# Cross-attention maxima split after their transpose, and the output projection's rest taken by GpSimd

## The chip, the cores and the metric

The kernel runs on the eight cores of one Trainium2 chip, two cores per batch element. The metric is the device time in microseconds of the slowest core. A core has five engines with a queue each, worked off in order: TensorE (PE), VectorE (DVE), ScalarE (ACT), GpSimd (POOL) and SyncE (SP), which here only issues copies. Engines wait for each other by semaphores that are set by hand.

## The reference

One decoder layer in float32: causal self-attention, a strided cross-attention, and an expert FFN, each behind a layer norm and added to the input. What matters here is the cross-attention (1024 queries, 1024 keys, 16 heads of 32, a head sees every fourth key) and its output projection:

```python
scores = jnp.einsum('bhtd,bhsd->bhts', q, k) * SCALE
scores = jnp.where(hepos_mask, -jnp.inf, scores)
scores = jnp.where(key_padding_mask[:, None, None, :], -jnp.inf, scores)
attn = jax.nn.softmax(scores, axis=-1)
context = jnp.einsum('bhts,bhsd->bhtd', attn, v)
context = context.transpose(0, 2, 1, 3).reshape(B, T, D_MODEL)
return context @ Wo + bo
```

## The kernel before, in words

Nearly every float32 operand of TensorE is kept as two parts, a rounded one (`HI`, type fp32r) and the rest (`LO`, the value less its rounded part), and a product is made of three products of parts. Where a weight or an activation is split, ScalarE as a rule makes the rounded part and VectorE or GpSimd the rest.

Self-attention comes first (to about 147 us of the span), then the cross-attention stage (about 147 to 268 us), then the FFN. The cross-attention loop has 32 steps `k`, one per head and half of the queries; four steps are a group `n` with `j = k % 4`. Its work at step k:

- TensorE computes scores by query for head k+5 in two halves (`cross_scores`, line 490; the half's PSUM bank is free once VectorE has taken the maxima of head k+4), scores by key for head k (`scores_by_key`, line 510), and at some steps a transpose of maxima (`max_rows`, line 499), the sums (line 520, at j=1), the product with the values (line 532, at j=2), the queries of a later group (line 345, at j=3), the output projection of the first query block (`cross_output`, line 345, k = 21 to 24) and transposes of normalised rows (`transpose_z`, line 353).
- VectorE takes the maximum of each query's scores (`maxima`, line 1234, two instructions of 128x512 a head) and splits them in columns, 128x8 for a pair of heads (`split_maxima`, lines 1239 and 1241). TensorE transposes both parts at once, ScalarE copies the 16x128 result to `mx_rows` (line 1002), and one SyncE copy puts it into two rows of `q_st`, where the product by key subtracts the maxima. VectorE also inverts the sums (`invert`, lines 1247 to 1251), normalises the context (`normalise`, line 1259), makes the rest of the queries (line 1226), of `z` (line 1145), and of the output projection's weight `wo`, a quarter at a time (line 1155).
- ScalarE exponentiates head k's scores (line 997, two a head), and rounds what is to be split.
- GpSimd adds the two halves of the probabilities (`add_probs`, line 841), adds the bias to rows of `x` (`add_bias`, line 830), makes rests of the context (line 846) and of the FFN's first weight (line 851), and the layer norm's `rstd` and `shift` (lines 814 to 821).
- SyncE copies each head's queries to `q_st` (`stack_q`, lines 738 and 740, issued for head k+8) and each pair's maxima (`stack_max`, line 745).

Which step does what is written down in tables: `MAX_STEPS` (pair p at k = 2p-3), `WO_STEPS`, `W1_STEPS`, `XB_STEPS`, `CROSS_LN_STEPS`, `CONTEXT_STEPS`. PSUM banks 0 to 3 are handed out in turn by `Units.take`: TensorE waits on `free[bank]` of the unit that had the bank four units earlier.

In profile rows a tile has the name of its memory region: `wv` is `q_st`, `f_pt` holds `mx_rows`, `cp_sum` and `ctxn`, `zt` is `wo` or the context's parts, `f_v` the probabilities. A leading `f_` is the float32 view of a region.

## Time and profile before

| what | value |
|---|---|
| median of three runs | 390.95 us (390.5 to 391.08) |
| span of the slowest core in the profiled execution | 389.4 us (cores from 385.3) |
| TensorE / weight loads busy | 94% / 73% |
| VectorE busy, instructions | 72%, 485 |
| ScalarE, GpSimd busy | 43%, 32% |
| the chain that ended last | PE 74%, DVE 17%, ACT 2%, DMA 2%, POOL 1% |

The profiled execution has no separate time of its own: its span on the slowest core is 389.4 us, and 1.55 us lie between that and the median of the runs (390.95), which is taken here for what lies around a span. A profile row gives busy time and, behind it, the idle time of the engine just before such instructions with what ended it. The granted TensorE clock (PEclk) is a share of full speed: 1.00 is the 2.4 GHz level, 0.50 the 1.2 GHz level.

### The profile page before, as it was taken

The page shows a single profiled execution, that of the slowest core. Times are in us where ns is not written, and L with a number is a line of the kernel's source. Part 1 is how long each engine was busy: PE and PEld are TensorE (multiplying, and loading weights), DVE is VectorE, ACT ScalarE, POOL GpSimd, SP SyncE. Part 2 cuts the span into 40 slices and gives each one's busy share as a digit, 9 for nine tenths or more (in the row PEclk, how much of TensorE's full clock was granted, in tenths as well). Part 3 has the DMA queues.
Part 4 walks back from the last instruction along what each step waited for, and adds up shares of the span by engine and source line. Part 5 has one row for each costly group of instructions (what it writes and reads, how often), then busy time and mean ns, then how long its engine had stood idle before and what let it go on. Part 6 is the DMA issues. An engine that isn't in the chain of part 4 may idle for free.

```text
span 389.4 us, 5237 instructions; the slowest of 8 cores (385.3 to 389.4 us)
## 1 busy us (share of the span) xinstructions
PE 366.8 (94%) x1894; PEld 285.7 (73%) x1894; DVE 280.1 (72%) x485; ACT 165.9 (43%) x310; POOL 125.3 (32%) x133
## 2 busy tenths in 40 slices
PE   6999799999999998989959999999999999999995
PEld 6867688988888886746526567545888888887994
DVE  2789654574474568688998968954779996776845
ACT  2484214343234321354544542682524664455710
POOL 4229601200010033336746765521744310000061
PEclk9899999999999999969978999999999999999999
DMA  7950140420504750144212242005020000000013
GB/s 205 299 188 1 14 162 0 119 58 0 177 2 135 197 129 14 28 109 140 66 39 63 64 147 64 3 8 210 0 69 0 1 3 0 0 2 0 2 40 108
DMA packets 12138, 27.88 MB, mean 72 GB/s; under 512 B 1937, under 2 KB 5138, under 8 KB 10706
## 3 DMA queue, kind: packets, MB, share of 16 engines
q1 hardware_dynamic: 12034, 27.17, 24.1%
q0 software_dynamic: 80, 0.39, 0.3%
q8 instruction: 15, 0.25, 0.3%
q14 instruction: 9, 0.07, 0.1%
HBM read 19.04 MB, written 2.10 MB: 54 GB/s over the span
## 4 chain that ended last, share of the span: by engine, by line
PE 74%; DVE 17%; ACT 2%; issue 2%; DMA 2%; POOL 1%; SPq 0%; DVEq 0%; ACTq 0%; POOLq 0%
PE psum L345 43%; PE psum L567 11%; PE psum L459 5%; DVE cmx L1234 4%; PE psum L364 3%; PE psum L490 3%; PE psum L520 2%; PE psum L510 2%; PE psum L353 2%; DVE cmx_hl L1239 2%; DMA smalls<-in_smalls 2%; DVE zt L1155 1%; PE psum L532 1%; DVE cwq L1174 1%; DVE cmx_hl L1241 1%
## 5 line engine op out<-in xcount | busy, mean ns | idle before, releaser
L1234 DVE TENSOR_REDUCE cmx<-psum 128x2 f32<-128x512 f32 x64 | 41.9, 681 | 10.2 <-PE psum L490 9.6
L997 ACT ACTIVATE f_v<-psum 128x512 f32<-128x512 f32 x64 | 34.7, 595 | 28.4 <-PE psum L510 28.4
L1289 DVE SCALAR_TENSOR_TENSOR f_zt<-psum,smalls,f_v 128x512 f32<-128x512 f32 x64 | 43.3, 742 | 0.0
L841 POOL TENSOR_TENSOR f_pt<-f_v 128x512 f32<-128x512 f32 x24 | 31.1, 1305 | 33.5 <-PE psum L520 17.1
L490 PEld LDWEIGHTS psum<-keys,wv 97*128 97x128 f32 x128 | 23.9, 206 | 22.1 <-issue 18.0
L814 POOL TENSOR_SCALAR rstd<-mv 128x1 f32<-128x1 f32 x24 | 6.1, 256 | 102.9 <-DVE mv L1135 102.6
L490 PE MATMUL psum<-keys,wv 97*128 97x256 f32 x128 | 29.2, 317 | 8.1 <-DVE cmx L1234 7.9
L345 PE MATMUL psum<-zt,q 128*128 128x256 f32 (+2 forms) x192 | 34.1, 332 | 0.0
L1022 ACT ACTIVATE f_zt<-f_zt 128x1024 f32<-128x1024 f32 x32 | 33.5, 1052 | 1.3 <-DVE f_zt L1289 1.3
L1015 ACT ACTIVATE f_p<-psum,smalls 128x512 f32<-128x512 f32 x16 | 11.0, 688 | 49.0 <-PE psum L345 49.0
L345 PEld LDWEIGHTS psum<-zt,q 128*128 128x128 f32 x192 | 29.6, 190 | 3.1
L459 PE MATMUL psum<-v,pt 128*128 128x512 f32 x108 | 27.0, 396 | 0.3 <-DVE inv L1179 0.3
L510 PE MATMUL psum<-wv,keys 99*128 99x512 f32 x64 | 24.3, 449 | 1.3 <-ACT f_v L997 1.1
L345 PE MATMUL psum<-wv,zt 128*128 128x512 f32 x108 | 24.9, 390 | 0.0
L345 PE MATMUL psum<-q,cwq 128*128 128x512 f32 x96 | 24.0, 398 | 0.5 <-DVE f_p L1247 0.5
L830 POOL TENSOR_TENSOR xs<-xs,vec 128x512 f32<-128x512 f32 x16 | 24.2, 1539 | 0.0
L345 PEld LDWEIGHTS psum<-wv,zt 128*128 128x128 f32 x108 | 20.2, 188 | 4.2
L567 PE MATMUL psum<-pt,v 128*128 128x512 f32 x96 | 23.0, 390 | 0.1
L567 PE MATMUL psum<-pt,keys 128*128 128x512 f32 x96 | 23.1, 389 | 0.0
L345 PE MATMUL psum<-zt 128*128 128x512 f32 x96 | 23.0, 394 | 0.0
L345 PE MATMUL psum<-zt,a 128*128 128x512 f32 x96 | 22.8, 393 | 0.2 <-DVE zt L1145 0.2
L459 PEld LDWEIGHTS psum<-v,pt 128*128 128x128 f32 x108 | 19.6, 188 | 4.2 <-issue 0.5
(150 smaller groups left out, 717.0 us busy)
## 6 DMA issues: line engine op xcount, KB each, us to landing
f_cwq<-in_classes SPq DMA_DIRECT2D x4, 1024.0 KB, 7.4
f_v<-in_s_wqk SPq DMA_DIRECT2D x4, 512.0 KB, 7.8
xs<-in_x SPq DMA_DIRECT2D x8, 256.0 KB, 10.4
wv<-p SPq DMA_DIRECT2D x16, 128.0 KB, 2.5
wv<-inv SPq DMA_DIRECT2D x16, 128.0 KB, 2.6
f_wv<-in_s_wvT SPq DMA_DIRECT2D x1, 1024.0 KB, 13.0
cross_keys<-inv SPq DMA_DIRECT2D x4, 256.0 KB, 6.7
keys<-cross_keys SPq DMA_DIRECT2D x4, 256.0 KB, 3.5
```

Of the source, the lines that this page charges most:

```text
L345: last = nc.tensor.matmul(out, lhs(a, c), rhs(r, c), start=(c == 0 and n == 0), stop=(c == KC - 1 and n == len(PARTS) - 1))
L364: last = nc.tensor.matmul(out, m_hl[:, a, k, 0, c * P:(c + 1) * P], m_hl[:, r, k, 1, :], start=(k == 0 and n == 0), stop=(k == KC - 1 and ...
L459: last = nc.tensor.matmul(out, pT[:, i % 2, a, j, :], v[:, r, j, :], start=(j == 0 and n == 0), stop=(j == i and n == len(PARTS) - 1))
L490: last = nc.tensor.matmul(sps[:, s, q % 2 * KEYS:(q % 2 + 1) * KEYS], q_st[0:BY_QUERY, n % 2, j, q * P:(q + 1) * P], k_st[0:BY_QUERY, r, j ...
L510: nc.tensor.matmul(stps[:, c, :], k_st[0:BY_KEY, n % STRIDE, j, c * P:(c + 1) * P], q_st[0:BY_KEY, n % 2, j, :], start=True, stop=True).th ...
L567: last = nc.tensor.matmul(out, w2[e // (E // 2)][:, a, e % (E // 2), c * P:(c + 1) * P], h[:, u % 3, r, :], start=(n == 0), stop=(n == len ...
L830: nc.gpsimd.tensor_tensor(xs[:, i, :], xs[:, i, :], vec[:, :], ALU.add).then_inc(xb_done, 1)
L841: nc.gpsimd.tensor_tensor(cp_sum[:, j, :], cpT[:, n % 2, j, 0, :], cpT[:, n % 2, j, 1, :], ALU.add).then_inc(cp_added, 1)
L997: nc.scalar.activation(cpT[:, n % 2, j, c, :], stps[:, c, :], ACT.Exp, scale=cross_scale).then_inc(cp_done, 1)
L1022: nc.scalar.activation(diff[:, u % 2, at, :], diff[:, u % 2, at, :], ACT.Square, accum_out=sq[:, part, u // E, u % E:u % E + 1]).then_inc( ...
L1234: nc.vector.tensor_reduce(cmx[:, k // 2 % 4, at:at + 2], sps[:, s, :].rearrange("p (a n) -> p a n", a=2), AX.X, ALU.max).then_inc(cmax_don ...
L1289: nc.vector.scalar_tensor_tensor(diff[:, u % 2, c, :], units.filled(dve, "rec", u, c), b2[:, e, c:c + 1], zf[:, blk, c, :], ALU.add, ALU.s ...
```

## The change

Four things are altered.

1. The maxima are transposed as they are (8 rows). ScalarE copies the 8x128 result from PSUM with rounding into the `HI` half of `mx_rows`, and VectorE subtracts that from PSUM into the `LO` half (`max_rest`), which frees the PSUM bank. The two column instructions of `split_maxima` and their semaphore are gone. SyncE makes two copies a pair, one per part.
2. `max_rest` stands at step k of `MAX_STEPS`, where `split_maxima` stood a step earlier. Ahead of the maxima of an even head k >= 8 VectorE also waits for the transpose of four pairs earlier.
3. The rest of `wo` is made on GpSimd (`wo_rest`).
4. `WO_STEPS`, `W1_STEPS` and `XB_STEPS` are moved: wo from steps 8, 10, 12, 14 to 0, 2, 4, 6; the first half of w1 from 14, 16, 18, 20 to 17, 19, 21, 23; the bias rows from 8, 9, 10, 11 to 16, 19, 22, 25.

```diff
-        WO_STEPS = {2 * GH + 2 * c: c for c in range(KC)}
-        W1_STEPS = {3 * GH + 2 + 2 * c: (0, c) for c in range(KC)}
+        WO_STEPS = {2 * c: c for c in range(KC)}
+        W1_STEPS = {4 * GH + 1 + 2 * c: (0, c) for c in range(KC)}
-        XB_STEPS = {2 * GH + i: CROSS_LN + QT + i for i in range(QT)}
+        XB_STEPS = {4 * GH + 3 * i: CROSS_LN + QT + i for i in range(QT)}
...
-                out = units.take(pe, "mx", p)
-                pe.wait_ge(cmax_split, 2 * (p + 1))
-                nc.tensor.transpose(out[0:4 * QT, 0:P], cmx_hl[:, p % 4, :, :].bitcast(FP32).rearrange("p h n -> p (h n)"),
-                                    ident[:, :]).then_inc(units.s_full("mx", p), 1)
+                out = units.take(pe, "mx", p, split=True)
+                pe.wait_ge(cmax_done, 4 * (p + 1))
+                nc.tensor.transpose(out[0:2 * QT, 0:P], cmx[:, p % 4, :], ident[:, :]).then_inc(units.s_full("mx", p), 1)
...
+                row = q_st[MAX_ROW:BY_KEY, n % 2, 2 * pair:2 * pair + 2, :].bitcast(FP32)
                 units.left(sp, "mx", p)
-                sp.dma_start(q_st[MAX_ROW:BY_KEY, n % 2, 2 * pair:2 * pair + 2, :].bitcast(FP32).rearrange(
-                    "h j (q s) -> h (j q) s", s=P), mx_rows[0:4 * QT, p % 4, :]).then_inc(mx_in[p % 4], 16)
+                for part in (HI, LO):
+                    sp.dma_start(row[part:part + 1, :, :].rearrange("h j q -> h (j q)"),
+                                 mx_rows[0:2 * QT, p % 4, part, :].bitcast(FP32)).then_inc(mx_in[p % 4], 16)
...
+            def wo_rest(c):
+                pool.wait_ge(wo_hi, c + 1)
+                nc.gpsimd.tensor_tensor(wo[:, LO, c, :], wo_raw[:, LO, c, :], wo[:, HI, c, :].bitcast(FP32),
+                                        ALU.subtract).then_inc(wo_lo, 1)
...
+                src = units.filled(act, "mx", p)[0:2 * QT, 0:P]
                 if p >= 4:
-                    act.wait_ge(mx_in[p % 4], 16 * (p // 4))
-                nc.scalar.copy(mx_rows[0:4 * QT, p % 4, :], units.filled(act, "mx", p)[0:4 * QT, 0:P]
-                               ).then_inc(units.s_free("mx", p), 1)
+                    act.wait_ge(mx_in[p % 4], 32 * (p // 4))
+                nc.scalar.copy(mx_rows[0:2 * QT, p % 4, HI, :], src).then_inc(units.s_hi("mx", p), 1)
...
             def maxima(k, halves=(0, 1)):
+                if k % 2 == 0 and k >= 8:
+                    units.filled(dve, "mx", k // 2 - 4)
...
-            def split_maxima(p):
-                dve.wait_ge(cmax_done, 4 * (p + 1))
-                nc.vector.tensor_copy(cmx_hl[:, p % 4, HI, :], cmx[:, p % 4, :]).then_inc(cmax_split, 1)
-                dve.wait_ge(cmax_split, 2 * p + 1)
-                nc.vector.tensor_tensor(cmx_hl[:, p % 4, LO, :], cmx[:, p % 4, :], cmx_hl[:, p % 4, HI, :].bitcast(FP32),
-                                        ALU.subtract).then_inc(cmax_split, 1)
+            def max_rest(p):
+                src = units.rounded(dve, "mx", p)[0:2 * QT, 0:P]
+                nc.vector.tensor_tensor(mx_rows[0:2 * QT, p % 4, LO, :], src, mx_rows[0:2 * QT, p % 4, HI, :].bitcast(FP32),
+                                        ALU.subtract).then_inc(units.s_free("mx", p), 1)
...
-                    if k + 1 in MAX_STEPS:
-                        split_maxima(MAX_STEPS[k + 1])
+                    if k in MAX_STEPS:
+                        max_rest(MAX_STEPS[k])
...
-                    if k - 1 in WO_STEPS:
-                        rest_of_rows(wo_hi, wo_raw, wo, WO_STEPS[k - 1], wo_lo)
```

Three places in the engines' queues. First VectorE at steps 11 to 13 (line 1234 is a head's maxima, 1259 the normalisation, 1155 the rest of `wo`), before:

```order
L1234 TENSOR_REDUCE cmx<-psum 128x2 x2
L1259 TENSOR_TENSOR f_pt<-psum,f_p 128x512
L1155 TENSOR_TENSOR zt<-f_zt,zt 128x512
L1234 TENSOR_REDUCE cmx<-psum 128x2 x2
L1239 CAST cmx_hl<-cmx 128x8
L1241 TENSOR_TENSOR cmx_hl<-cmx,cmx_hl 128x8
L1226 SCALAR_TENSOR_TENSOR inv<-psum,smalls,inv 128x512
L1234 TENSOR_REDUCE cmx<-psum 128x2 x2
L1155 TENSOR_TENSOR zt<-f_zt,zt 128x512
L1234 TENSOR_REDUCE cmx<-psum 128x2 x2
```

and of the change (the maxima are now line 1239, the normalisation 1262, `max_rest` 1244):

```order
L1239 TENSOR_REDUCE cmx<-psum 128x2 x2
L1244 TENSOR_TENSOR pt<-psum,pt 8x128
L1262 TENSOR_TENSOR f_pt<-psum,f_p 128x512
L1239 TENSOR_REDUCE cmx<-psum 128x2 x2
L1229 SCALAR_TENSOR_TENSOR inv<-psum,smalls,inv 128x512
L1239 TENSOR_REDUCE cmx<-psum 128x2 x2
L1244 TENSOR_TENSOR pt<-psum,pt 8x128
L1239 TENSOR_REDUCE cmx<-psum 128x2 x2
```

The two rests of `wo` and the column split are gone, and `max_rest` stands between the maxima of step 11 and the normalisation.

Second VectorE at steps 26 and 27, the end of the stage; before (1239 and 1241 are the last pair's split, 1247 to 1251 the inversion, 1145 rests of normalised rows, 1259 the normalisation of group 5):

```order
L1234 TENSOR_REDUCE cmx<-psum 128x2 x2
L1239 CAST cmx_hl<-cmx 128x8
L1241 TENSOR_TENSOR cmx_hl<-cmx,cmx_hl 128x8
L1247 STREAM_TRANSPOSE f_p<-psum 128x512
L1249 RECIPROCAL inverse<-f_p 128x16
L1251 STREAM_TRANSPOSE f_p<-inverse 128x512
L1133 BN_STATS stats<-xs 128x6
L1135 BN_AGGR mv<-stats 128x2
L1145 TENSOR_TENSOR q<-psum,q 128x4x128
L1259 TENSOR_TENSOR f_pt<-psum,f_p 128x512
L1145 TENSOR_TENSOR q<-psum,q 128x4x128 x3
```

and of the change:

```order
L1239 TENSOR_REDUCE cmx<-psum 128x2 x2
L1250 STREAM_TRANSPOSE f_p<-psum 128x512
L1252 RECIPROCAL inverse<-f_p 128x16
L1254 STREAM_TRANSPOSE f_p<-inverse 128x512
L1141 BN_STATS stats<-xs 128x6
L1143 BN_AGGR mv<-stats 128x2
L1244 TENSOR_TENSOR pt<-psum,pt 8x128
L1153 TENSOR_TENSOR q<-psum,q 128x4x128
L1262 TENSOR_TENSOR f_pt<-psum,f_p 128x512
L1153 TENSOR_TENSOR q<-psum,q 128x4x128 x3
```

The last pair's instruction has moved from ahead of the inversion to behind it, directly ahead of the first 1145/1153 and of the normalisation.

Third GpSimd at steps 24 to 27 (846/847 rest of the context, 851/857 rest of w1, 814 to 822 the layer norm's factors), before:

```order
L846 TENSOR_TENSOR zt<-f_pt,zt 128x512
L851 TENSOR_TENSOR cwq<-f_cwq,cwq 128x512
L814 TENSOR_SCALAR rstd<-mv 128x1
L816 TENSOR_TENSOR rstd<-rstd,half 128x1
L821 TENSOR_SCALAR shift<-mv,rstd 128x1
L814 TENSOR_SCALAR rstd<-mv 128x1
L816 TENSOR_TENSOR rstd<-rstd,half 128x1
L821 TENSOR_SCALAR shift<-mv,rstd 128x1
```

and of the change:

```order
L847 TENSOR_TENSOR zt<-f_pt,zt 128x512
L857 TENSOR_TENSOR cwq<-f_cwq,cwq 128x512
L815 TENSOR_SCALAR rstd<-mv 128x1
L817 TENSOR_TENSOR rstd<-rstd,half 128x1
L822 TENSOR_SCALAR shift<-mv,rstd 128x1
L831 TENSOR_TENSOR xs<-xs,vec 128x512
L815 TENSOR_SCALAR rstd<-mv 128x1
L817 TENSOR_TENSOR rstd<-rstd,half 128x1
L822 TENSOR_SCALAR shift<-mv,rstd 128x1
```

A bias row (line 831) now stands between the factors made at step 25 and those of step 26.

## Rows read from the trace of the kernel before

**Rows 1.** Cores view: span and granted clock of two cores.
```profile
core 0: 387.1 us, clock 0.985
...
core 6: 389.4 us, clock 0.976
```

**Rows 2.** TensorE's waits, core 6, 155 to 266: us, times, longest.
```profile
PE psum L490 <- DVE cmx L1234: 7.2, 6, 4.6
PE psum L499 <- DVE cmx_hl L1241: 1.5, 3, 0.7
PE psum L510 <- ACT f_v L997: 1.1, 2, 0.7
PE psum L345 <- DVE f_p L1247: 0.5, 1, 0.5
```

**Rows 3.** TensorE's waits, core 0, same stretch.
```profile
PE psum L490 <- DVE cmx L1234: 3.9, 7, 0.9
PE psum L499 <- DVE cmx_hl L1241: 2.7, 3, 1.5
```

**Rows 4.** TensorE's timeline, core 6: start, length, instructions, wait before.
```profile
200.58 0.77 PE L490 MATMUL psum<-keys,wv 97*128 97x256 f32 x2 [4.58 <-DVE cmx L1234]
...
206.64 1.92 PE L532 MATMUL psum<-f_v,v_sb 128*32 128x512 f32 x16
...
214.92 0.47 PE L490 MATMUL psum<-keys,wv 97*128 97x256 f32 x2 [0.90 <-DVE cmx L1234]
...
218.58 1.92 PE L532 MATMUL psum<-f_v,v_sb 128*32 128x512 f32 x16
```

**Rows 5.** Windows, core 6: busy by engine, then PEclk, DMA.
```profile
168.00:170.00 2.00, 1.24 (x7) 1.03 (x6) 1.97 (x5) 0.59 (x1) 1.36 (x3) 0.77 0.07 13
200.00:202.00 2.00, 1.42 (x5) 1.26 (x5) 1.93 (x5) 0.19 (x1) 0.00 (x0) 0.50 0.00 0
```

**Rows 6.** VectorE's split of the maxima, core 6: ns min, median, max.
```profile
L1239 DVE CAST cmx_hl<-cmx x16: 171/279/1283, 149.9 to 249.8; 128x8 fp32r<-128x8 f32 x16
L1241 DVE TENSOR_TENSOR cmx_hl<-cmx,cmx_hl x16: 166/168/1208, 150.1 to 250.1; 128x8 fp32r<-128x8 f32 x16
```

**Rows 7.** Timelines of VectorE and GpSimd; line 1155 on core 0.
```profile
195.46 4.37 DVE L1155 TENSOR_TENSOR zt<-f_zt,zt 128x512 fp32r<-128x512 f32 x1
...
198.00 1.28 POOL L830 TENSOR_TENSOR xs<-xs,vec 128x512 f32<-128x512 f32 x1
...
L1155 DVE TENSOR_TENSOR zt<-f_zt,zt x4: 676/685/694, 186.8 to 210.1; 128x512 fp32r<-128x512 f32 x4
```

**Rows 8.** A VectorE subtraction's nearest relative, read from PSUM.
```profile
L1259 DVE TENSOR_TENSOR f_pt<-psum,f_p x8: 673/678/692, 182.7 to 268.0; 128x512 f32<-128x512 f32 x8
```

**Rows 9.** SyncE's copies: issue time, one issue, landing time.
```profile
L745 SPq DMA_DIRECT2D wv<-f_pt x16: 626/674/743, 152.7 to 254.1; - x16
...
212.03 0.59 SPq L740 DMA_DIRECT2D wv<-inv  x1
...
wv<-inv SPq DMA_DIRECT2D x16, 64.0 KB, 2.2
```

**Rows 10.** Timeline of core 6 at the end of the stage.
```profile
251.09 0.27 POOL L821 TENSOR_SCALAR shift<-mv,rstd 128x1 f32<-128x1 f32 x1
...
252.19 0.83 ACT L924 ACTIVATE z<-xs,shift,rstd 128x512 f32<-128x512 f32 x1
...
253.19 0.68 DVE L1259 TENSOR_TENSOR f_pt<-psum,f_p 128x512 f32<-128x512 f32 x1
...
253.87 0.24 ACT L1002 COPY f_pt<-psum 16x128 f32<-16x128 f32 x1
...
254.40 0.60 PE L353 MATMUL psum<-ident,z 128*128 128x128 f32 x4
...
256.04 1.92 PE L520 MATMUL psum<-f_v,ones 128*32 128x512 f32 x16
```

**Rows 11.** TensorE's timeline of core 7 at the same place.
```profile
251.97 3.57 PE L520 MATMUL psum<-f_v,ones 128*32 128x512 f32 x16
```

More of the change, by code:

```diff
@@ L170, in decoder_layer @@
         cmx = sb("cmx", 4, 2 * QT)
-        cmx_hl = sb("cmx_hl", 4, 2, 2 * QT, dt=FP32R)
         inverse = sb("inverse", BLK // SQ)
@@ L216, in decoder_layer @@
         cpT = view(r_v, 0, 2, GH, KT, BLK, dt=FP32)
-        mx_rows = view(r_pt, 0, 4, P, dt=FP32)
+        mx_rows = view(r_pt, 0, 4, 2, P)
         cp_sum = view(r_pt, 1024, GH, BLK, dt=FP32)
@@ L287, in decoder_layer @@
         q_stacked = [[sem(f"q_stacked{p}{j}") for j in range(GH)] for p in range(2)]
-        cs_full, cmax_done, cmax_split = sem("cs_full"), sem("cmax_done"), sem("cmax_split")
+        cs_full, cmax_done = sem("cs_full"), sem("cmax_done")
         mx_in = [sem(f"mx_in{i}") for i in range(4)]
@@ L505, in scores_by_key @@
                 if j % 2 == 0:
-                    pe.wait_ge(mx_in[k // 2 % 4], 16 * (k // 8 + 1))
+                    pe.wait_ge(mx_in[k // 2 % 4], 32 * (k // 8 + 1))
                 for c in range(KT):
@@ L888, in _ @@
                         add_probs(k)
+                    if k in WO_STEPS:
+                        wo_rest(WO_STEPS[k])
                     if k in CONTEXT_STEPS:
@@ L1151, in weights_rest @@
                                         ).then_inc(done, 1)
-            def rest_of_rows(rounded, raw, dst, c, done):
-                dve.wait_ge(rounded, c + 1)
-                nc.vector.tensor_tensor(dst[:, LO, c, :], raw[:, LO, c, :], dst[:, HI, c, :].bitcast(FP32), ALU.subtract
-                                        ).then_inc(done, 1)
             def m_rest(k):
@@ L1420, in _ @@
             maxima(1)
-            split_maxima(0)
             z_lo(CROSS_LN + QT + 1)
@@ L1424, in _ @@
             maxima(3)
-            split_maxima(1)
+            max_rest(0)
             combine(TT - 1)
             maxima(4)
+            max_rest(1)
             cross_q(2)
```

## The prediction

> **What bounds the kernel now.** I read the view of the cores first: the slowest core, 6, needs 389.4 us and is 2.3 us behind core 0 [rows 1]. The chain that ended last is TensorE's in self-attention and in the FFN. Only in the cross-attention stage does it pass to VectorE and back, so that is where I asked for TensorE's waits. From 155 to 266 us core 6's TensorE idles 7.2 + 1.5 + 1.1 + 0.5 = 10.3 us, nearly all for VectorE [rows 2]. One of these waits is 4.58 us long, before step 13's first scores [rows 4]. Core 0 has no such wait and idles 3.9 us for the maxima and 2.7 us for their split, where core 6 has 7.2 and 1.5 [rows 2, 3]: 2.1 us less in sum, which nearly is the difference of the spans. Outside the stage the change touches nothing.
>
> An idle stretch costs a second time. Behind the 4.58 us wait the granted clock is 0.50, the 1.2 GHz level [rows 5], and the same work, from a step's first scores to the value product of the next, takes 206.64 - 200.58 = 6.06 us there and 218.58 - 214.92 = 3.66 us at full clock [rows 4]: 2.4 us lost. A first such stretch begins about 169 us [rows 5], behind shorter waits.
>
> Why VectorE is late: the column split is tiny (0.28 and 0.17 us at the median), but its two instructions reach 1.28 and 1.21 us [rows 6], about the length of one GpSimd tensor instruction (1.28 us). The rest of `wo` takes 0.69 us on core 0 and once 4.37 us on core 6. That one ends at 199.83, 0.55 us after the last of several GpSimd instructions ends at 198.00 + 1.28 = 199.28 [rows 7]. So VectorE stood still while GpSimd worked.
>
> The Trainium skill ("SBUF — State Buffer", Who interferes with whom) says that the two engines share a pair of ports as an exclusive lock, taken by VectorE for casts in a two-port mode and for two SBUF inputs against a GpSimd instruction that reads SBUF. An instruction with one SBUF input stays outside it. By that `max_rest` would never be held; if it were held like the old split, it would take up to 1.2 us, as below.
>
> **The change, part by part.**
>
> *The split leaves VectorE.* For a pair 0.28 + 0.17 us, at worst 2.5 us, goes [rows 6], and one `max_rest` comes. No row shows an 8x128 subtraction from PSUM. Below it stands the 128x8 one (0.17 us), above it 1.21 us, that one when held [rows 6]. The 128x512 one from PSUM takes 0.68 us [rows 8]. Between the 8 and 512 columns (0.17 and 0.68 us) 128 columns give 0.29 us; I take that, since it is the same operation. `max_rest` waits for ScalarE's copy, which stands behind both exponentials of the step: about 0.3 us per pair that hides while TensorE does the sums (j=1) or the next queries (j=3).
>
> *TensorE's transpose* no longer waits for the split: what it waits for it has already waited for in the same step. This and the relief of VectorE take the small waits. These are 10.3 - 4.58 = 5.7 us, of which the longer of the two waits for ScalarE (0.7 us, at step 28) is not relieved [rows 2]: 5.0 us. I keep 2.4 of them: in steps 4 and 5 VectorE has two normalised tiles, the queries and the maxima to do in a row (an estimate of 1.5 us), and at each j=0 TensorE's next scores wait a few tenths for a maximum. **Gain 2.6**; bounds 0 and 5.0.
>
> *The rest of wo leaves VectorE.* The 4.58 us wait goes but for some 0.2: **gain 4.4** on core 6. The clock has no reason to fall there: **gain 2.4**. On core 0 the two waits at that place are shorter, but the clock fell as well. On GpSimd four instructions at 1.28 us [rows 7] are added to steps 0 to 6, where it only has the probabilities to add; bias rows and w1 move out of steps 8 to 16 and into its later ones. Hidden behind this is GpSimd's own idle time: by the order of its queue the fullest eight steps hold 17 such instructions, 17 x 1.28 = 22 us, where four steps last 214.92 - 200.58 = 14.3 us [rows 4] and eight some 27.
>
> The Trainium skill ("GPSIMD Engine Reference", Engine selection) speaks against this part: two-input elementwise work is to stay on VectorE, GpSimd being about twice as slow. The rows agree, 1.28 against 0.69 us; if the path ran through GpSimd the part would lose 4 x 0.6 = 2.4 us instead of gaining.
>
> *SyncE's second copy.* 16 more issues of 0.67 us [rows 9] = 10.8 us over the stage. Behind the copies of a pair at j=3 the queries for head k+8 are queued. Before, at step 15, their last issue is at 212.03 and lands 2.2 us later, at 214.2 [rows 9]; they are needed when step 18 begins, a little over a us before its value product at 218.58 [rows 4], so at 217.4: 3.2 us to spare. The change takes 0.67 us (the copy), some 0.35 (`max_rest` behind ScalarE's copy) and 0.9 (the wait before 214.92 gone): 1.3 us stay. **Cost 0**; if the cover were gone, a us for each us later, at some six places.
>
> *What comes late at the end.* In step 27 the last `max_rest` stands ahead of a rest of `z` and of the normalisation of group 5, and it waits for ScalarE's copy, which before ran at 253.87 to 254.11. The normalisation, before at 253.19 [rows 10], frees the PSUM bank into which TensorE transposes the next normalised rows at 254.40. Now GpSimd has one bias row more ahead of step 26's `shift`: that ended at 251.09 + 0.27 = 251.36, will end 1.3 us later at 252.66, and ScalarE's 252.19 becomes 252.66 [rows 10], 0.47 us late. Then the copy ends at 254.6, `max_rest` at 254.95, the rest of `z` at 255.6 and the normalisation at 256.3: TensorE's 254.40 becomes 256.3. **Loss 1.9.** Only the product of the next head's scores stands between, so nothing covers it.
>
> With the 0.7 us already there this makes over 2 us of idle TensorE in some 3. On core 7 the 0.7 alone was enough: its sums behind it took 3.57 us, where core 6's took 1.92 [rows 10, 11]. I take it that the clock falls on all cores: **loss 1.65.**
>
> *The sum* for core 6: 4.4 + 2.6 + 2.4 - 1.9 - 1.65 = 5.85, so 389.4 - 5.85 = 383.55 us. Core 0 gains 2.1 less, 3.75, and ends at 383.35. The slowest core then has 383.6; with the 1.55 us around a span (390.95 - 389.4) 385.1 us.
>
> **The rivals.**
>
> 1. *The clock stays up.* If the clock falls neither near 169 us nor at the end, 2.4 (the price of one stretch, taken for the first too) + 1.65 more are gained: 381.0. For it: steps 0 to 5 lose about 0.7 us of idle time. Against: what is left there, 1.5 us, is not much less than before. Only one of the two: 382.7 to 383.4. Chance of both 0.12.
> 2. *The relief is taken up.* VectorE waits for ScalarE in every pair where it waited for nobody, and the small waits stay (2.6 not gained), or queries land late by a few tenths: 387.0 to 389. For it: the copy of ScalarE ends no earlier than the second maximum. Against: the work that follows on TensorE at j=1 and j=3 covers it. Chance 0.17.
> 3. *Nothing comes of it:* 390.2 to 391.7. Core 6's 4.37 us was a chance meeting of two engines; another of that kind, GpSimd now held by a VectorE cast at the stage's end say, takes back what is won. Chance 0.04.
> 4. *Slower: SyncE's queue.* The queries land behind the two copies of the maxima. From 1.3 us later than I work out, each us more costs a us at some six places of j=3; to lose the 5.85 gained the copies would have to be 1.3 + 5.85/6 = 2.3 us later each, more than three further issues. Then 391.7 and above, to 394. SyncE waited for much of the stage, which speaks against it. Chance 0.06.
> 5. *The chain moves:* the forecast, 382.7 to 387. Chance 0.61.
>
> **How the numbers follow.** The time is 385.1, that of case 5. The range reaches to case 1 below (381.0) and well into case 2 above, 388.5: outside stay cases 3 and 4, the end of case 2 and some of case 1, under 0.2. 0.2% of the time before is 0.8 us, about what a measurement of this kernel tells from no change: faster is cases 1, 2 and 5, 0.90; within 0.2% 0.04; slower 0.06.
>
> **What would show it.** In the changed kernel's profile: no wait of TensorE over 1 us at step 13 and PEclk 1.00 from 195 to 210 us; `max_rest` at 0.25 to 0.35 us with no instance near 1.2; no 1155-like row on VectorE; SyncE's rows for the queries still waiting for others and not TensorE for them. At the end of the stage a TensorE wait of one to two us before the transpose of step 28, ended by VectorE's normalisation, and a PEclk dip behind it on most cores. I am wrong if TensorE waits for SyncE's copies or for GpSimd's sum of the probabilities, if the small waits do not shrink, or if the end costs nothing.

## The result and the profile after

The changed kernel takes 403.53 us (median of four executions, 402.39 to 404.89) against 390.73 us before (390.36 to 391.08): ratio 1.0338, interval 1.0297 to 1.0379. It is 3.4% slower; 385.1 us was predicted. The cores view of the profiled execution (404.89 us) shows where that time is.

```profile
core 0: 381.5 us, clock 0.980
core 1: 379.6 us, clock 0.989
core 2: 400.7 us, clock 0.912
core 3: 400.8 us, clock 0.915
core 4: 402.6 us, clock 0.903
core 5: 402.7 us, clock 0.909
core 6: 381.7 us, clock 0.987
core 7: 382.5 us, clock 0.980
```

Four cores end where the forecast put them or a little earlier: core 6 at 381.7 us (383.55 forecast, 389.4 before [rows 1]), core 0 at 381.5 (383.35 forecast). The other four need some 20 us more at a lower mean clock. They are two pairs of neighbours, 2 and 3, 4 and 5. In the other three executions it was the cores 0 and 1, the cores 4 and 5, and both of these pairs. The four executions of the kernel before, none above 391.08 us, are all too short to have had such a pair, so the ratio of 1.0338 compares executions that have one with executions that have none. The windows of core 2 (busy time by engine, then granted clock, DMA share, GB/s) show what such a pair meets:

```profile
170.00:174.00 4.00, 3.52 (x15) 1.38 (x15) 2.40 (x5) 1.51 (x4) 0.00 (x0) 0.64 0.64 145
174.00:178.00 4.00, 4.00 (x33) 2.28 (x30) 2.76 (x5) 2.08 (x4) 3.69 (x3) 0.94 0.89 316
178.00:182.00 4.00, 4.00 (x21) 3.36 (x20) 2.76 (x6) 1.83 (x4) 4.00 (x5) 0.92 0.01 3
182.00:186.00 4.00, 3.92 (x22) 2.08 (x21) 3.42 (x6) 2.87 (x6) 1.07 (x1) 0.81 0.28 61
...
340.00:344.00 4.00, 4.00 (x18) 3.30 (x17) 3.12 (x6) 2.76 (x5) 0.00 (x0) 0.91 0.00 0
344.00:348.00 4.00, 4.00 (x19) 3.30 (x18) 2.00 (x4) 2.12 (x4) 0.00 (x0) 1.00 0.00 0
```

From about 180 to 342 us the granted clock is 0.81 (but for 3.4 us at 0.50 from 253 us on), a third level beside 1.2 and 2.4 GHz that the one trace of the kernel before does not show: 0.81 x 2.4 = 1.95 GHz. It comes while TensorE is busy without a break, and goes while TensorE is just as busy. I call such a pair held. The page of the slowest core, 5, has the same in its row of the clock:

```profile
PEclk9999899999999999978888888788888888999999
```

A core that is not held shows what the change itself does. TensorE's waits on core 6, 155 to 266 us (total, times, longest), where [rows 2] had 10.3 us:

```profile
PE psum L490 <- DMA wv<-p: 2.9, 2, 1.5
PE psum L509 <- ACT f_v L1005: 1.4, 2, 1.1
PE psum L353 <- DVE f_pt L1262: 1.1, 1, 1.1
PE psum L490 <- DVE cmx L1239: 0.7, 4, 0.2
PE psum L345 <- DVE xs L1217: 0.4, 1, 0.4
```

Of VectorE's 7.2 + 1.5 us in [rows 2] 0.7 are left. New is the first line: TensorE waits for SyncE's copies of the queries. Its timeline, from core 2, and that of SyncE's queue ahead of it:

```profile
167.84 0.50 PE L490 MATMUL psum<-keys,wv 97*128 97x256 f32 x2 [1.55 <-DMA wv<-p]
...
170.48 0.50 PE L490 MATMUL psum<-keys,wv 97*128 97x256 f32 x2 [1.43 <-DMA wv<-p]
```
```profile
160.86 0.60 SPq L739 DMA_DIRECT2D wv<-p  x1
163.57 1.38 SPq L746 DMA_DIRECT2D wv<-pt  x2
165.00 0.61 SPq L737 DMA_DIRECT2D wv<-p  x1
165.65 0.59 SPq L739 DMA_DIRECT2D wv<-p  x1
```

Between 161.46 and 163.57 us SyncE waits for `max_rest`, and then the two copies of the maxima take 1.38 us; the queries that the scores at 167.84 us need are issued at 165.65 and land some 2.2 us later. On cores 3, 5 and 7 the two waits are one of 3.1 to 3.2 us; cores 0, 1 and 4 have only one of 1.5 to 1.6 us for these copies.

### The profile page after: what moved, and what is told of

The parts are those of the page before. It is cut to its first block, busy times and chain, and to the rows that moved or that the text cites. A ratio compares the mean times of both kernels' runs of the same rounds, so it can differ in the third digit from the quotient of the medians.

```text
span 402.7 us, 5249 instructions; the slowest of 8 cores (379.6 to 402.7 us)
## 1 busy us (share of the span) xinstructions
PE 384.5 (95%) x1894; PEld 299.2 (74%) x1894; DVE 262.3 (65%) x465; ACT 166.7 (41%) x310; POOL 128.5 (32%) x137
## 4 chain that ended last, share of the span: by engine, by line
PE 80%; DVE 6%; DMA 5%; ACT 2%; SPq 2%; POOL 2%; issue 2%; ACTq 0%; DVEq 0%; POOLq 0%
PE psum L345 45%; PE psum L566 12%; PE psum L459 5%; PE psum L490 5%; DMA f_cwq<-in_classes 4%; PE psum L509 4%; PE psum L531 4%; PE psum L519 3%; PE psum L353 2%; DVE cwq L1177 1%; SPq L711 1%; DMA wv<-p 1%; DVE q L1189 1%; DVE wv L1158 1%; POOL rstd L817 1%
## 5 line engine op out<-in xcount | busy, mean ns | idle before, releaser
L490 PEld LDWEIGHTS psum<-keys,wv 97*128 97x128 f32 x128 | 25.0, 216 | 18.8 <-issue 11.5
L345 PE MATMUL psum<-q,cwq 128*128 128x512 f32 x96 | 27.1, 438 | 0.0
L345 PE MATMUL psum<-zt 128*128 128x512 f32 x96 | 26.4, 436 | 0.0
L566 PE MATMUL psum<-pt,keys 128*128 128x512 f32 x96 | 25.1, 414 | 0.0
L1280 DVE CAST pt<-f_p 128x512 fp32r<-128x512 f32 x16 | 7.5, 471 | 26.9 <-ACT f_p L1023 26.8
L345 PEld LDWEIGHTS psum<-zt 128*128 128x128 f32 x96 | 20.6, 218 | 6.0 <-issue 2.1
L566 PE MATMUL psum<-pt,v 128*128 128x512 f32 x96 | 24.8, 412 | 0.1
## 6 DMA issues: line engine op xcount, KB each, us to landing
f_wv<-in_s_wvT SPq DMA_DIRECT2D x1, 1024.0 KB, 13.6
```

The lines of the kernel that those rows point to most:

```text
L345: last = nc.tensor.matmul(out, lhs(a, c), rhs(r, c), start=(c == 0 and n == 0), stop=(c == KC - 1 and n == len(PARTS) - 1))
L490: last = nc.tensor.matmul(sps[:, s, q % 2 * KEYS:(q % 2 + 1) * KEYS], q_st[0:BY_QUERY, n % 2, j, q * P:(q + 1) * P], k_st[0:BY_QUERY, r, j ...
L566: last = nc.tensor.matmul(out, w2[e // (E // 2)][:, a, e % (E // 2), c * P:(c + 1) * P], h[:, u % 3, r, :], start=(n == 0), stop=(n == len ...
```

## The experiments

A pair counts as held where the mean clock of both cores is below 0.94; an execution has four pairs. The ratios compare executions without a held pair. Where a kernel had none without one (the changed kernel, and two variants below, with ratios of 1.0276 and 1.0543), its held executions are set against those of the kernel before that are not held. Each group below ran on one chip, and chips differ in how often they hold a pair; so each share of held pairs stands beside that of the kernel before on the same chip. The pairs of one execution are not independent, so the chances that I give come from shuffling whole executions. Some counts in the expectations are off: the changed kernel was held in 6 of 16 pairs in its first executions (not 5) and in 18 of 24 in its second ones (not 17), the two variants named in the first expectation on the second chip in 6 of 48 (not 7), and the profiled held pairs were twelve by then where the expectation for the filled waits says nine.

**First chip: which part, the copies, or the neighbours' data?** The kernel before was held in 3 of 68 pairs.

The move alone: `wo_rest` and the new tables put into the kernel before.

```diff
+                    if k in WO_STEPS:
+                        wo_rest(WO_STEPS[k])
...
-                    if k - 1 in WO_STEPS:
-                        rest_of_rows(wo_hi, wo_raw, wo, WO_STEPS[k - 1], wo_lo)
```

> The kernel before with the rest of wo alone moved to GpSimd (with the three tables), the split of the maxima left on VectorE. What is to be explained: in the changed kernel one or two pairs of neighbouring cores run from about 181 to 343 us at a granted clock of 0.81 and end at 400 to 402 us, the other cores at 378 to 384. Theory A, the stage got too dense: TensorE has lost nearly all its waits for VectorE in steps 6 to 24, and two neighbours that run so are held at 0.81. Here the small waits for the split stay (before 5.7 us without the 4.58 us one), so no core at 0.81, all at 383 to 386 us, the time about 386. Theory B, the start behind a long wait for SyncE's copies (1.5 to 3.2 us at steps 4 and 5) sets it off: this kernel has no second copy, so no core at 0.81 either. Theory D, it comes from the move (GpSimd's two-input work beside TensorE) or from the chip of that run: pairs at 0.81 and 400 us or more here too.

Measured: 390.81 us, ratio 1.0005 (0.9983 to 1.0027); held 1 of 48. The move is worth nothing. Its waits on core 4:

```profile
PE psum L510 <- ACT f_v L1004: 2.8, 4, 1.1
PE psum L490 <- DVE cmx L1236: 2.2, 6, 0.8
PE psum L499 <- DVE cmx_hl L1243: 2.2, 3, 1.0
PE psum L353 <- DVE z L1146: 1.1, 1, 1.1
PE psum L345 <- DVE f_p L1249: 1.0, 1, 1.0
```

No 4.58 us wait, but 9.3 us in sum: four waits of about a us have come in its place, each longer than its like in [rows 2] or new. They are one for the split, just behind a rest of `wo` on GpSimd, one for a rest of `z`, one for the inversion, and one for ScalarE at the end of the stage. Only 2 of 8 cores had the long wait in the profiled execution before.

The maxima alone: the changed kernel with `rest_of_rows` back on VectorE and the old tables.

```diff
-        WO_STEPS = {2 * c: c for c in range(KC)}
+        WO_STEPS = {2 * GH + 2 * c: c for c in range(KC)}
```

> The changed kernel with the rest of wo back on VectorE, at its old steps, and the old tables; the maxima's rounded part and rest stay in PSUM. Theory A (density): until step 8 it is as dense as the changed kernel, so pairs at 0.81 in at least some executions, 400 us or more; only the wait at step 13 comes back. Theory B (the start behind the wait for SyncE's copies): the same, since the copies are there. Theory D (the move on GpSimd): no core at 0.81, about 387 to 389 us. With the first kernel this parts the maxima from the move.

Measured: 385.85 us, ratio 0.9852 (0.9813 to 0.9891); held 3 of 24. The whole gain is the maxima's. The long meeting of VectorE with GpSimd is still there, on two of eight cores; VectorE's and then TensorE's timeline of core 3:

```profile
202.33 3.83 DVE L1156 TENSOR_TENSOR zt<-f_zt,zt 128x512 fp32r<-128x512 f32 x1
```
```profile
206.90 0.47 PE L490 MATMUL psum<-keys,wv 97*128 97x256 f32 x2 [2.59 <-DVE cmx L1237]
```

But core 3 ends at 382.2 us, and core 0, which has no such wait, at 383.9; core 1, which has it too, ends at 384.1.

SyncE's queue in another order:

```diff
-                if k in MAX_STEPS:
-                    stack_max(MAX_STEPS[k])
                 if k + 2 * GH < NH:
                     stack_q(k + 2 * GH)
+                if k in MAX_STEPS:
+                    stack_max(MAX_STEPS[k])
```

> The changed kernel, SyncE's queue alone in another order: in each step the queries for head k+8 are issued ahead of the two copies of the maxima. TensorE's waits of 1.4 to 3.2 us for the copies at steps 4 and 5 should go, and with them the 1.2 GHz stretch at 169 us: undisturbed cores 2.5 to 5 us shorter, 376 to 379. Theory A (density): denser still, so as many pairs at 0.81 as in the changed kernel (5 of 16 there) or more, slowest core near 398. Theory B (the start behind the wait sets it off): no core at 0.81, the time near 380.

Measured: ratio 0.9822 (0.9776 to 0.9868), 383.8 us where no pair was held; held 3 of 24. The copies cost 1.5 us on the slowest core (383.8 against the 385.3 below, three executions against six, with intervals that overlap), less than the 2.5 us expected, since waits of 0.6 and 0.8 us stay at the same place. Theory B alone would have given no held pair, and falls as the only cause.

Neighbours on different batches, the instructions unchanged:

```diff
-        b = core // 2
+        b = core % BATCHES
```

> The changed kernel, instruction for instruction, but the two cores that compute one batch sit at b and b+4 in place of 2b and 2b+1, so that neighbours have different data. Theory C, the pair is held because its cores do the same work on nearly the same data: no core at 0.81, or cores b and b+4 together. Theories A and B: as in the changed kernel, one or two pairs 2b, 2b+1 at 0.81 in most executions and 402 to 405 us; which neighbours are hit then goes by where the cores sit, not by what they compute.

Measured: 385.27 us (384.55 to 386.47), ratio 0.9861 (0.983 to 0.9891); held 0 of 24. Two rows of its cores view:

```profile
core 0: 382.2 us, clock 0.987
core 1: 383.5 us, clock 0.983
```

This is the changed kernel instruction for instruction with no pair held, and it takes what was predicted, 385.1 us. On this chip no variant's share of held pairs can be told from the 3 of 68 of the kernel before, and the changed kernel itself did not run here. That the data are the reason did not stand, as the next chip shows.

**Second chip.** The kernel before was held in 10 of 44 pairs.

> The changed kernel itself, beside the kernel with neighbours apart. So far pairs of neighbours at 0.81: changed kernel 5 of 16 (four executions), its two variants with the maxima in PSUM and the same neighbours 7 of 48, the kernel before 3 of 84, the changed kernel with neighbours on different batches 0 of 24. Theory C (neighbours with the same data are held): here again some 4 to 8 of 24 or more, the slowest core at 400 in at least half of the executions, while those with neighbours apart stay at 0. Theory D (chip and moment decide, not the kernel): here no more pairs than in the kernel before of this call. In executions without such a pair all theories expect 385 us.

Measured: 403.28 us, ratio 1.0332 (1.0261 to 1.0403); held 18 of 24, all eight cores in two executions of six. This agrees with the first result. But 8 of the 11 executions of the kernel before had a held pair here as well, and took 403.68 to 409.33 us: over all executions the medians are 403.28 for the changed kernel and 406.31 for the kernel before. The change costs time only where it adds a held pair to an execution that had none.

> The changed kernel with both: SyncE issues the queries ahead of the maxima's copies, and neighbours compute different batches. Theory C: no core at 0.81 although TensorE waits less, 383.5 to 384 us in every execution, as in the undisturbed ones of the queries-first kernel. Theory A (density of TensorE alone): pairs at 0.81 in some executions, since it is the densest kernel so far.

The two edits above together, queries first and neighbours on different batches. Measured: ratio 0.9855 (0.9784 to 0.9926); held 5 of 32. Theory C is down: neighbours on different data are held. The share is far below 18 of 24 though.

The end of the stage mended, on top, by two edits at once (`max_rest` behind the normalisation, and the bias rows earlier):

```diff
-        XB_STEPS = {4 * GH + 3 * i: CROSS_LN + QT + i for i in range(QT)}
+        XB_STEPS = {2 * GH + 2 * i: CROSS_LN + QT + i for i in range(QT)}
...
-                    if k in MAX_STEPS:
+                    if k in MAX_STEPS and j == 1:
                         max_rest(MAX_STEPS[k])
...
                         normalise(n - 1)
+                    if k in MAX_STEPS and j == 3:
+                        max_rest(MAX_STEPS[k])
```

> The kernel with queries first and neighbours apart, and the end of the stage mended: the last steps' max_rest stands behind the normalisation of its step (at j=3), and the four bias rows go to steps 8, 10, 12, 14. The prediction priced this end at 1.9 us of waits and 1.65 us of clock. If that is right: the waits of 1.12 and 1.13 us at 240 to 246 us fall to 0.7 and 0, no core's clock falls at 240 to 250, and the time comes 1.5 us (waits alone) to 3.2 us below the kernel without it. Rival: the stretch at 1.2 GHz stays for the 0.7 us wait that remains, gain 1.5 us or less.

Measured: ratio 0.9744 (0.9667 to 0.9821), 379.7 to 382.0 us where no pair was held; held 5 of 32. The waits of core 6 at the end:

```profile
PE psum L509 <- ACT f_v L1005: 1.0, 2, 0.7
PE psum L353 <- DVE f_pt L1262: 0.5, 1, 0.5
```

Against 0.9855 for the kernel without it that is 1.1% or 4.3 us, more than the 3.2 expected, with intervals of 0.8% either way.

The same with `wo` back on VectorE and the old tables:

> As the kernel with the mended end, but the rest of wo back on VectorE with the old tables. If the move to GpSimd was worth what the prediction gave it on a core that meets the 4.37 us hold (4.4 + 2.4 us), the executions in which a core meets it are up to 6 us longer than those of the kernel above; if the long hold is rare without the split, as the maxima-only run says (385.4 against 385.3 us), no difference, within 1 us.

Measured: 401.45 us, ratio 1.0276 (1.0181 to 1.0372); held 15 of 24. What GpSimd does at these steps cannot be read from the time, but the share of held pairs is back at the changed kernel's, though neighbours are apart and the queries go first. So these two do not lower it by themselves. What does differ is how many cores go through a stretch at 0.50 near 170 us. From 168 to 176 us the granted clock is below 1.00 on 3 of 8 profiled cores in each of the two kernels held in 5 of 32, and on 7 of 8 here and 8 of 8 in the changed kernel, held in 15 and 18 of 24. The rows of core 0, first with the mended end and `wo` on GpSimd, then with `wo` on VectorE:

```profile
168.00:176.00 8.00, 7.55 (x52) 4.53 (x53) 7.66 (x15) 5.25 (x12) 6.43 (x7) 1.00 0.43 107
```
```profile
168.00:176.00 8.00, 7.20 (x32) 4.18 (x34) 5.18 (x11) 3.69 (x8) 3.14 (x3) 0.57 0.47 124
```

That is one profiled execution of each kernel. In the profile of the kernel before, held in 10 of 44 here, all eight cores have such a stretch, so it cannot be the whole reason.

**Third chip: what sets it off?** The kernel before was held in 11 of 68 pairs.

> The changed kernel once more, as the measure for the three beside it. On the chip of the last call 17 of its 24 pairs ran at 0.81 for 161 us, against 10 of 44 of the kernel before, and in every profiled case but one the clock fell to 0.81 within 179 to 183 us. Expected: again well more pairs than the kernel before on this chip, and the fall at 179 to 183 us in the profile.

Measured: 403.6 us; held 13 of 28, in each of seven executions. In the profiled one the clock fell later, at 258 us (windows of core 4):

```profile
256.00:260.00 4.00, 4.00 (x28) 1.72 (x30) 1.33 (x3) 1.08 (x2) 1.28 (x1) 0.91 0.79 260
260.00:264.00 4.00, 4.00 (x25) 2.20 (x18) 2.16 (x4) 0.00 (x0) 0.00 (x0) 0.81 0.27 68
```

As at 180 us, a stretch at 0.50 has just ended and a large load of weights is on its way.

The load of w1 five steps later:

```diff
-                if k == GH:
+                if k == 9:
```

> The changed kernel with the 1 MB load of the first half of w1 issued at step 9 in place of step 4, some 15 us later. Theory E, the load sets it off: it lands at 177 us at over 400 GB/s while TensorE has just come back to full clock, and 0.81 follows 2 to 5 us later; here the fall then comes at about 195 us or not at all, and pairs get fewer. Theories A (density) and G (the step from 1.2 to 2.4 GHz): the fall stays at 179 to 183 us, as many pairs as in the changed kernel beside it.

Measured: 390.81 us, ratio 0.9978 (0.9951 to 1.0004); held 9 of 52, the share of the kernel before, against 13 of 28 (by chance about one time in 55). That speaks for the load. But the load delays the queries that share the queue, and TensorE gets a wait of 1.1 to 3.2 us between 194 and 199 us (2.9 us on core 2, the longest of its three for the copies), so it is not the load alone that moved.

TensorE's waits at steps 4 and 5 filled with work:

```diff
+                if 0 in halves and k in (9, 10):
+                    m, i = divmod(k - 1, GH)
+                    pe.wait_ge(cmax_done, 2 * (k - 1) + 1)
+                    for f in range(12 if k == 9 else 6):
+                        nc.tensor.matmul(sps[:, 0, f % 2 * KEYS:(f % 2 + 1) * KEYS],
...
```

> The changed kernel with TensorE's waits for SyncE's copies at steps 4 and 5 filled: before it waits for the queries of heads 9 and 10 it repeats score matmuls of the head before, 12 and 6 of them, about 2.4 and 1.2 us, overwritten by the true ones. Theory G, the step of the clock from 1.2 to 2.4 GHz on busy neighbours sets it off (in all nine profiled pairs at 0.81 at least one neighbour had come back to full clock 4 to 7 us earlier): with no stretch at 1.2 GHz near 170 us no fall at 180 us; undisturbed cores end at 378 to 382. Theory A (density): more pairs at 0.81, from an earlier time, 172 to 178 us. Theory E (load): as in the changed kernel.

Measured: ratio 0.9873 (0.9837 to 0.991), 385.2 us where no pair was held; held 7 of 32, half the share of the changed kernel (by chance about one time in 20). Six of the eight profiled cores had no 1.2 GHz stretch near 170 us, and none fell at 180 us; one pair fell at 255 us, behind such a stretch at 242 to 249 us. That speaks for the step up of the clock.

A pause at steps 7 and 8:

```diff
+                    if k in (7, 8):
+                        nc.vector.tensor_reduce(spare[0:BY_KEY, k - 7:k - 6], k_st[0:BY_KEY, 0:3, :, :]...
```

> The changed kernel with two idle reductions of 3072 columns (some 3 us each) on VectorE ahead of the maxima at steps 7 and 8, so that TensorE waits some 4 us at about 180 us; nothing uses their result. Theory A (density: TensorE in a run without waits is what neighbours are held for): no fall at 179 to 183 us, fewer pairs, undisturbed cores 4 to 7 us longer, 386 to 389, so that the kernel ends below the changed kernel beside it by some 14 us where that one is held. Theories E and G: the fall comes before or in spite of the wait, 400 us and more.

Measured: 410.68 us, ratio 1.0543 (1.0505 to 1.0581); held 24 of 36, all eight cores twice. Core 4:

```profile
176.00:180.00 4.00, 4.00 (x29) 2.23 (x28) 3.49 (x7) 2.36 (x5) 4.00 (x4) 0.98 0.29 78
180.00:184.00 4.00, 3.05 (x14) 2.26 (x13) 4.00 (x5) 0.24 (x2) 1.53 (x2) 0.87 0.00 0
...
188.00:192.00 4.00, 3.09 (x15) 1.82 (x15) 3.49 (x7) 1.32 (x3) 0.00 (x0) 0.50 0.14 29
192.00:196.00 4.00, 4.00 (x30) 1.59 (x22) 2.22 (x4) 1.08 (x2) 2.79 (x3) 0.72 0.30 77
```

The clock falls at 181 us, before the 4.16 us wait that the pause makes, and that wait does not end the hold: 0.50 for a while, then 0.81 again until 342 us. A rest of 4 us once the pair is held did not end it. What a wait ahead of the fall does was to be seen on the next chip.

**Fourth chip: neighbours in step.** Each core's trace has a time base of its own. I aligned those of a pair by the fall, taken as one event, since the two holds of a pair have the same length to 0.01 us (161.58 us on cores 2 and 3 of the changed kernel, 160.77 on 4 and 5). In all 12 pairs that were profiled as they fell at about 180 us the two cores then stood within 1.2 us of each other in the program (start of the same VectorE reduction, at step 8). I had the cores set apart by a loop of matmuls that are overwritten, its turns taken from the core's number:

```diff
+                if 0 in halves and k == 11:
+                    pe.wait_ge(cmax_done, 2 * (k - 1) + 1)
+                    with pe.Fori(0, 1 + 5 * odd):
+                        for f in range(4):
...
```

> The changed kernel with a loop of repeated score matmuls (overwritten by the true ones) on TensorE ahead of head 11's scores at step 6: one turn of four on even cores, six turns on odd ones, some 4 to 5 us more. Theory H, two neighbours in step at the end of the first dense steps set off the 0.81: the neighbours now stand 2 to 8 us apart, nearly no pair at 0.81 (under 1 in 10), the slowest core an odd one at 385 to 388 us. Theory A (density alone), E (load) or G (clock step): as many pairs as in the kernel beside it with the loop on all cores, 400 us and more.

> The same loop, six turns on every core, so that neighbours stand as in the changed kernel. Theory H: pairs at 0.81 as often as in the changed kernel (13 of 28 and 18 of 24 pairs on the last two chips), slowest core at 404 to 407 us. If the loop itself, which keeps TensorE busy while VectorE and the copies catch up, takes the hold away, both kernels show few pairs and theory H has no support from them.

Measured: held 1 of 48 with the loop on odd cores, 3 of 48 with it on all, 5 of 92 for the kernel before. This chip hardly holds a pair, so nothing is told apart. Ratios 0.9933 (0.9899 to 0.9967) and 0.9949 (0.9932 to 0.9967).

The loop on odd cores, on top of the kernel with the mended end:

> The kernel with queries first, neighbours on different batches and the mended end (380 us where no pair was held, 400 where one was), with the loop on odd cores. Theory H: 384 to 386 us in nearly every execution, below the kernel before (391) and, in the median, below the changed kernel by some 18 us. Theories A, E, G: pairs held in half of the executions, 400 us and more.

Measured: 382.95 us (381.6 to 383.27), ratio 0.9797 (0.9767 to 0.9828); held 0 of 24. It beats the kernel before by 2.0%, on a chip that seldom holds a pair.

A short wait on VectorE ahead of the fall:

> The changed kernel with an idle reduction of 1024 columns (some 1.3 us) on VectorE ahead of the maxima at steps 5 and 6, so that TensorE waits about 1 us twice between 173 and 180 us, as for the split before; nothing uses the results. Theory A in its milder form (neighbours in step are held only if both run without waits ahead of 180 us, which the old waits prevented): pairs fall to the kernel before's share (about 1 in 6), undisturbed cores at 383 to 386 us. If the share stays at a half or more, waits ahead of the fall are not what protected the kernel before.

Measured: ratio 0.9905 (0.9874 to 0.9935); held 1 of 24. On this chip that is no verdict on the share.

**Fifth chip.** The two kernels with the loop again; the kernel before was held in 7 of 92.

> The loop on odd cores alone, as before. Theory H (neighbours in step are held): under 1 pair in 10 at 0.81 whatever the chip, and fewer than with the loop on all cores; undisturbed 386 to 390 us. Any other theory: the same share of pairs as with the loop on all cores.

> The loop on all cores, as before. If the kernel before is held here in more than 1 pair of 10, theory H expects at least as large a share here, and clearly more than with the loop on odd cores. If the kernel before is hardly held, nothing is told apart, and the question stays open.

Measured: held 11 of 56 with the neighbours apart in time, 6 of 48 with the loop on all cores. More, not fewer, though by chance one time in five; theory H had foretold under one in ten. That speaks against it, but does not settle it, since the profiled pair fell long before the loop, where its cores had not yet been set apart. Core 6:

```profile
8.00:12.00 4.00, 4.00 (x20) 3.51 (x19) 1.95 (x4) 1.14 (x2) 0.01 (x1) 1.00 0.99 298
12.00:16.00 4.00, 4.00 (x20) 3.35 (x19) 3.06 (x7) 2.54 (x5) 1.00 (x2) 0.89 1.02 293
16.00:20.00 4.00, 4.00 (x19) 3.36 (x18) 3.33 (x8) 0.84 (x2) 1.72 (x4) 0.81 1.03 373
...
176.00:180.00 4.00, 4.00 (x22) 3.11 (x21) 3.97 (x9) 2.43 (x6) 3.57 (x5) 0.98 0.20 49
```

This pair fell at 13.6 us, with the first loads in flight at 293 to 373 GB/s, and came back at 176.5: 163 us, about as long as the holds from 180 to 342. The other ten pairs were not profiled, so whether a pair that the loop has set apart can fall at 180 us is not shown.

## Why the prediction was wrong

*The step that failed* is in the prediction's first part: "Outside the stage the change touches nothing", and with it a sum that knows only one way for the clock to lose time, a stretch at 0.50 behind an idle TensorE. The time came out for the cores that were left alone, and all the rivals were of the same kind. None had a pair of cores at 0.81 for 160 us, far into the FFN, and more often than before. That costs a held core 20 us, some 14 more than all the terms together bring.

*What is shown of it.* The changed kernel is held in 37 of 68 pairs in its three measurements, the kernel before in 21 of 128 beside it; each of the 17 executions of the changed kernel had a held pair, and 16 of the 32 of the kernel before. Held pairs are the whole of the loss: with none, the same instructions, neighbours on different batches, take 385.27 us. The kernel before on these chips is held too; it had only not met it in the executions that I had. Neighbours on different data are held too, and a wait behind the fall does not end it. In the profiled pairs the clock falls at three places, at about 13, 180 and 255 us; at the last two a stretch at 1.2 GHz had ended on at least one of the two cores 4 to 7 us earlier, and weights were being loaded or had just landed. Taking either away (the waits filled, the load later) lowered the share to 7 of 32 and 9 of 52, from 13 of 28. The two together are not enough: core 6 of the first profile, in a pair that was not held, had both:

```profile
170.00:174.00 4.00, 4.00 (x17) 1.79 (x18) 1.90 (x4) 1.32 (x3) 0.19 (x1) 0.57 0.73 201
174.00:178.00 4.00, 4.00 (x31) 2.25 (x30) 3.25 (x6) 2.18 (x5) 4.00 (x4) 1.00 0.75 248
178.00:182.00 4.00, 4.00 (x22) 3.33 (x20) 2.80 (x6) 2.41 (x6) 4.00 (x4) 1.00 0.03 8
```

*What stays open.* What else it takes, and which part of the change brings it. The move and the maxima were taken apart only on the first chip, which hardly holds a pair: 1 of 48 with the move alone, 3 of 24 with the maxima alone. Each edit moved other waits as well. That the kernel before is held less because its cores have a wait of 0.4 to 0.7 us at about 180 us (for VectorE, on two of the eight for ScalarE) is my reading, not shown.

The Trainium skill ("TensorE: Matmul & The Clock Gate", Seeing it yourself) tells of a peak-current limiter that takes a whole die to 13/16 of the clock once three of its cores run dense matmuls, and holds it while the load lasts. The level agrees: 13/16 is 0.8125, 0.81 in the rows. The rest does not: in the first profile two neighbours are held while the other two of their die are not (381.5 and 379.6 us beside 400.7 and 400.8), and a hold that the end of the kernel does not cut off lasts 161 to 163 us and no longer, with TensorE 4.00 of 4.00 us busy on both sides of the release. The measurement decides. Part of the rule may still be in it: where all eight cores were held, on the second chip, the four holds of a die were equally long, 161.15 us on cores 0 to 3 and 161.91 on cores 4 to 7. By the rule the kernel before would be held in every execution; half of them were not.

*The other steps, on a core that is not held:*

- The small waits: 2.6 us forecast. VectorE's two lines fell from 8.7 us, 4.1 without the long one, to 0.7: a gain of 3.4. Undersized.
- The rest of `wo`: 4.4 + 2.4 us forecast for core 6. The wait and the stretch at 199 us are gone, but the move alone gains nothing (1.0005), and the changed kernel without it is as fast (0.9852 against 0.9861). Wrong: a core without the long meeting of VectorE and GpSimd ends as late, so the slowest core gains nothing by its going, and with the move alone other waits take its place. The trace of the kernel before had said so. Core 5 has a 4.6 us wait as well, and ends only 0.6 us behind core 0, which has none:

```profile
core 5: 387.7 us, clock 0.985
...
PE psum L490 <- DVE cmx L1234: 7.8, 7, 4.6
```

  What core 6 has beyond core 5 is more time at 0.50 from 155 to 266 us, 13.7 us against 10.2.
- SyncE's second copy: "Cost 0" was wrong. I worked out the slack at step 15; it was missing at steps 4 and 5, where the copies of the maxima wait for `max_rest` with the queries behind them: 1.5 to 3.2 us of waits a core, of which reordering gives back about 1.5. This was rival 4's mechanism at a price too small to decide.
- `max_rest`: 0.29 us forecast, 0.27 measured, never longer than 0.28:

```profile
L1244 DVE TENSOR_TENSOR pt<-psum,pt x16: 259/269/279, 153.5 to 242.9; 8x128 fp32r<-8x128 f32 x16
```

- The end of the stage: the chain that was foretold is there, in its order. Core 6, VectorE and then TensorE:

```profile
242.90 0.28 DVE L1244 TENSOR_TENSOR pt<-psum,pt 8x128 fp32r<-8x128 f32 x1 [0.79 <-ACT pt L1011]
...
243.71 0.67 DVE L1262 TENSOR_TENSOR f_pt<-psum,f_p 128x512 f32<-128x512 f32 x1
```
```profile
242.40 0.89 PE L509 MATMUL psum<-wv,keys 99*128 99x512 f32 x2 [1.13 <-ACT f_v L1005]
244.43 0.66 PE L353 MATMUL psum<-ident,z 128*128 128x128 f32 x4 [1.15 <-DVE f_pt L1262]
```

  Waits grew from 0.7 to 2.3 us (1.6, forecast 1.9), though the one before the transpose is 1.15 us and the rest stands ahead of it, for ScalarE. The clock falls behind them on all eight cores (0.71 from 244 to 248 us on core 6; 1.65 us forecast). Mending it gave back 4.3 us, by two edits that were not taken apart.

The terms do not explain the 385.27 us of the kernel with no pair held. On core 6 TensorE's waits fell by 4.0 us in sum (10.5 to 6.5; forecast 5.1), but its time at 0.50 from 155 to 266 us fell from 13.7 to 6.8 us, worth some 3.4 us by my estimate (forecast 0.75). On core 0 the waits fell by 2.9 us, the time at 0.50 stayed at 10.2 us, and yet it gained 5.6. So part of the gain stands in no term, and that the time meets the 385.1 us is partly luck.

## What to carry to other kernels

Before costing a change that makes TensorE busier, ask how often the kernel as it is loses a pair of cores to a third clock level, and take enough executions, on more than one chip, to know; four without a held pair said little here. Then compare held executions with held ones, and those without with those without. A gain of 1.5% in waits is worth less than a rise from one held pair in six to one in two. And where a queue gets one more thing to wait for, the slack has to be worked out at the fullest step, not at the one whose rows are at hand.

## What the hardware showed that I had not expected

- A granted clock of 0.81 that takes two neighbouring cores (2b and 2b+1), for the same length to 0.01 us, lasts 161 to 163 us, survives a wait of 4.16 us in between, and goes under full load. From about 180 us on it cost a core 17 to 21 us against the median of the cores of its execution that were not held.
- Chips differ: the kernel before was held in 3 of 68, 10 of 44, 11 of 68, 5 of 92 and 7 of 92 pairs on five of them.
- Some executions end at 413 to 432 us; two holds would give that, but none of them was profiled.
